# Eight ScalarE activations with a scale each, in place of one VectorE product with a broadcast

### What does this kernel compute?

```python
q, k, v = (split_heads(x @ w + bias) for w, bias in ((wq, bq), (wk, bk), (wv, bv)))
scores = einsum("bhqd,bhkd->bhqk", q, k) * 48 ** -0.5 + adj[:, None]
ctx = einsum("bhij,bhjd->bhid", softmax(scores), v)         # the division by the sums is the place of the change
h = rmsnorm(x + merge_heads(ctx) @ wo + bo, alpha1, gamma1)
ff = silu(h @ w1 + b1) @ w2 + b2
out = layernorm(x + rmsnorm(h + ff, alpha2, gamma2))
```

### What does the change do?

The reciprocal stays on VectorE. The product moves to ScalarE as eight activations per pair of heads, each of 128 partitions by 48 columns, whose scale is one column of the reciprocals. ScalarE runs them in step s behind its exponentials and behind its reads of the banks K, Q, V and S; the waits that stood ahead of the product go with it, and VectorE waits before it writes a slot of the reciprocals again.

```diff
@@ ScalarE
+            def normalise(b, pair, bank):
+                g = group(b, pair)
+                by_head = bank[:].rearrange("p (t h r) -> p t h r", t=QT, h=2)
+                mine = ctx_rows[:, :, 2 * DH * pair:2 * DH * (pair + 1)].rearrange("p t (h r) -> p t h r", h=2)
+                if g == 0:
+                    act.wait_ge(weights_lo[WO], 1)
+                if b:
+                    act.wait_ge(gather_done, DC * b)
+                act.wait_ge(inverse_ready, g + 1)
+                for t in range(QT):
+                    for h in range(2):
+                        last = act.activation(mine[:, t, h, :], by_head[:, t, h, 0:DH], ACT.Copy, scale=inverse[:, g % 2, t, h:h + 1])
+                last.then_inc(normed, 1)
...
+                    if kind == "N":
+                        normalise(b, i, bank)
...
-                read_banks(s, "G")
+                read_banks(s, "GN")
@@ VectorE
             def normalise(b, pair, bank):
                 g = group(b, pair)
                 by_head = bank[:].rearrange("p (t h r) -> p t h r", t=QT, h=2)
-                mine = ctx_rows[:, :, 2 * DH * pair:2 * DH * (pair + 1)].rearrange("p t (h r) -> p t h r", h=2)
                 dve.wait_ge(norm_done, g + 1)
+                if g >= 2:
+                    dve.wait_ge(normed, g - 1)
                 dve.reciprocal(inverse[:, g % 2, :, :], by_head[:, :, :, DH]).then_inc(inverse_ready, 1)
-                if g == 0:
-                    dve.wait_ge(weights_lo[WO], 1)
-                if b:
-                    dve.wait_ge(gather_done, DC * b)
-                dve.wait_ge(inverse_ready, g + 1)
-                dve.tensor_tensor(mine, by_head[:, :, :, 0:DH], inverse[:, g % 2, :, :].unsqueeze(3).broadcast_to([P, QT, 2, DH]),
-                                  ALU.mult).then_inc(normed, 1)
```

### What does the profiler show before the change?

The page is one execution under the profiler, slowest core; times in us unless marked ns, Lnnn a source line. Parts: engine busy times, 40 slices in busy tenths (PEclk is TensorE's granted clock), DMA queues, the critical chain, the costliest instruction groups (busy, mean ns, idle before and its releaser), DMA issues.

```text
span 261.8 us, 3670 instructions; the slowest of 8 cores (256.1 to 261.8 us)
## 1 busy us (share of the span) xinstructions
PE 244.1 (93%) x1283; PEld 182.6 (70%) x1283; DVE 189.8 (73%) x409; ACT 121.0 (46%) x231; POOL 76.2 (29%) x94
## 2 busy tenths in 40 slices
PE   6699899999999998999879999999999999999990
PEld 5576676555566654466535678899999888899990
DVE  3656887986768989798988499987556686537555
ACT  4443468527456565555677846543011133331111
POOL 3000155801010045004654095006753330057000
PEclk9589999999999999799999999999999999999998
DMA  5998310041332171402030432511401104000100
GB/s 147 266 324 245 69 19 1 8 126 19 99 103 59 19 198 29 134 3 60 9 113 21 163 116 69 145 64 16 165 10 36 38 18 145 0 0 3 60 30 30
DMA packets 14274, 20.79 MB, mean 79 GB/s; under 512 B 1454, under 2 KB 10160, under 8 KB 14256
## 3 DMA queue, kind: packets, MB, share of 16 engines
q1 hardware_dynamic: 13628, 18.39, 24.5%
q0 software_dynamic: 624, 2.17, 3.2%
q10 hardware_dynamic: 4, 0.00, 0.0%
HBM read 17.38 MB, written 1.57 MB: 72 GB/s over the span
## 4 chain that ended last, share of the span: by engine, by line
PE 77%; DVE 11%; ACT 5%; issue 3%; DMA 2%; SPq 0%; DVEq 0%
PE fill_ps L924 24%; PE score_ps L924 13%; PE fill_ps L1080 12%; PE score_ps L1014 9%; PE ctx_ps L1080 7%; PE ctx_ps L1028 7%; DVE score_ps L783 4%; DMA x_in<-in_xT_dram 2%; DVE probs L793 2%; ACT probs L651 2%; PE fill_ps L985 1%; PE fill_ps L978 1%; ACT ctx_raw L658 1%; DVE actl L828 1%; PE fill_ps L991 1%
## 5 line engine op out<-in xcount | busy, mean ns | idle before, releaser
L783 DVE CUSTOM_DVE_ANT_0 score_ps<-score_ps,adj_q 128x512 f32<-128x512 f32 x64 | 42.9, 711 | 17.5 <-PE score_ps L1014 17.4
L651 ACT ACTIVATE probs<-probs 128x512 f32<-128x512 f32 x64 | 38.5, 629 | 32.8 <-DVE probs L793 32.7
L793 DVE TENSOR_TENSOR probs<-score_ps,adj_k 128x512 f32<-128x512 f32 x64 | 41.0, 680 | 1.9 <-PE score_ps L1014 1.9
L1028 PE MATMUL ctx_ps<-probs,values 128*64 128x512 f32 x128 | 32.2, 625 | 0.0
L1014 PE MATMUL score_ps<-q_parts,k_parts 49*128 49x512 f32 x192 | 28.6, 402 | 2.2 <-ACT q_parts L629 1.0
L473 POOL TENSOR_TENSOR values<-values,gamma_b 128x384 f32<-128x384 f32 x8 | 8.2, 1020 | 73.7 <-ACT values L618 73.7
L1014 PEld LDWEIGHTS score_ps<-q_parts,k_parts 49*128 49x128 f32 x192 | 17.0, 188 | 8.2 <-DVE probs L793 3.8
L1080 PE MATMUL fill_ps<-w2h,acth 128*128 128x384 f32 x60 | 20.1, 335 | 0.0
L1080 PE MATMUL fill_ps<-w2h,actl 128*128 128x384 f32 x60 | 20.1, 334 | 0.0
L1080 PE MATMUL fill_ps<-w2l,acth 128*128 128x384 f32 x60 | 20.0, 334 | 0.0
L826 DVE CAST acth<-act_f 128x512 fp32r<-128x512 f32 x24 | 11.7, 487 | 11.4 <-ACT act_f L669 11.4
(11 more groups left out here) (165 smaller groups left out, 539.1 us busy)
## 6 DMA issues: line engine op xcount, KB each, us to landing
raw_ff<-in_L_gnn_w_dram SPq DMA_DIRECT2D x12, 384.0 KB, 3.5
adj_q<-in_adj_dram SPq DMA_DIRECT2D x8, 256.0 KB, 5.4
adj_k<-in_adjT_dram SPq DMA_DIRECT2D x8, 256.0 KB, 7.7
x_in<-in_xT_dram SPq DMA_DIRECT2D x6, 256.0 KB, 8.9
x_res<-in_x_dram POOLq DMA_DIRECT2D x2, 768.0 KB, 7.1
x_res<-in_x_dram SPq DMA_DIRECT2D x2, 768.0 KB, 4.4
out_dram<-h_rows SPq DMA_DIRECT2D x8, 192.0 KB, 1.9
k_parts<-k_parts SPq DMA_DIRECT2D x10, 60.0 KB
```

The lines of the kernel that those rows point to most:

```text
L651: act.activation(probs[:, slot, h, :], probs[:, slot, h, :], ACT.Exp).then_inc(exp_done, 1)
L783: dve.tensor_tensor_reduce(out=score_ps[u % 2][h][:], in0=score_ps[u % 2][h][:], in1=adj_q[:, i, :], scale=-1.0, scalar=BIG, op0=ALU.add, ...
L793: dve.tensor_tensor(probs[:, x_no % PROB_SLOTS, h, :], score_ps[u % 2][h][:], adj_k[:, i, :], ALU.add)\
L1028: last = pe.matmul(ctx_ps[HALF * h:HALF * (h + 1), :], values[:, b, kc, HEADS[pair][h], :], probs[:, x_no % PROB_SLOTS, h, :], start=(kc = ...
```

### How long did it take before?

| what | before |
|---|---|
| time, median of 3 runs | 262.97 us (262.08 to 263.15) |
| the profiled execution's own time | 263.56 us |
| its span on the slowest core, core 6 | 261.8 us |
| spans of the eight cores | 256.1 to 261.8 us |
| TensorE busy | 244.1 us, 93% |
| VectorE busy | 189.8 us, 73% |
| ScalarE busy | 121.0 us, 46% |
| GpSimd busy | 76.2 us, 29% |
| chain that ended last | TensorE 77%, VectorE 11%, ScalarE 5%, issue 3%, DMA 2% of the span |
| VectorE busy from 90 to 105 and from 120 to 135 us | 13.16 and 13.33 of 15 us |
| TensorE busy in the same two stretches | 13.62 and 12.73 of 15 us |

### What happened to the run time?

Run time went up by 1.2%.

| what | before | after |
|---|---|---|
| time, median | 262.92 us (262.08 to 263.15, 4 runs) | 265.77 us (265.29 to 266.76, 4 runs) |
| ratio, after to before | | 1.012, 95% interval 1.008 to 1.016 |
| spans of the eight cores | 256.1 to 261.8 us | 259.6 to 263.6 us |

The kernel became slower, by 2.9 us between the medians. Three of the four kernels under the experiments have among ten executions one that was slow as a whole (279.67, 267.47 and 290.01 us); it moves their medians by at most 0.1 us and is left out of the ratios. The page of after, on its slowest core, core 0: first the engines' busy times, then four groups with busy us, mean ns and idle before.

A forecast was written before the change was run, and what follows sets the result against it. TensorE was taken to make up most of the chain of waits, 77% of the span, with VectorE 11%. Minus 1.4 us in attention plus 1.0 at the last pair gave about minus 0.4: 262.6 us, range 260.4 to 264.8.

The forecast's parts named there:

- the term of plus 1.0 us for the last pair: Last pair, among the feed-forward products: contexts come 0.7 to 1.4 us later and TensorE waits that much longer; summed as plus 1.0.
- What slips behind the last pair is mostly absorbed: Feed-forward: weight split and SiLU behind the last pair slip to about 157 and 158 us; three rotating banks absorb most.
- TensorE waits 0.7 to 1.4 us longer for the last pair's contexts: Last pair: contexts there at 156.7 to 157.4 us, 0.7 to 1.4 us later, and TensorE waits that much longer.
- Eight activations take 1.4 to 2.1 us: ScalarE, each pair: about 210 ns per activation, somewhat more for the scale read; 1.4 to 2.1 us, less where they overlap.
- Attention gains 1.2 to 1.6 us: Seven attention steps: two or three removed VectorE products lie in stretches VectorE paces, a gain of 1.2 to 1.6 us.
- Exponentials are hardly delayed in attention: Attention steps: ScalarE would otherwise wait over 2 us for VectorE's next sums, so added activations hardly delay exponentials; nothing counted.
- The strongest way to a slower end: Late SiLU and weight split stall feed-forward products two to three us instead of one, no attention gain: 265 us.

### Why was the prediction wrong?

The prediction was 262.6 us, a loss of 1.0 us at the last pair against a gain of 1.4 us in attention. Measured were 265.77 us against 262.92. The main cause: the last pair's eight activations stand among the products of the feed-forward, ahead of a weight split (the high part that ScalarE makes of a loaded piece of weights) and a SiLU in ScalarE's program. ScalarE waited 2.10 us for the reciprocal and worked 1.65 us before it came to them. With that one pair back on VectorE and seven on ScalarE the kernel took 262.61 us, 0.9985 of before with an interval that holds 1; with that pair alone on ScalarE it took 267.07 us. So the term of plus 1.0 us for the last pair should have been 3.2 us, from 262.61 to 265.77.

- **What slips behind the last pair is mostly absorbed.** This is the step that failed. The prediction saw the weight split and the SiLU slip to about 157 and 158 us and held that "three banks in rotation should absorb most of that". That held for this SiLU: TensorE did not wait for it. It did not hold for the split, 6.5 us after the first SiLU in place of 2.9, which frees the buffer that the next load needs. That load was issued 3.5 us later. ScalarE waited 2.91 us for it ahead of the fifth SiLU, and TensorE, on the core that ended last, 1.0 us for this and a later SiLU; from the first SiLU to the first product of the second feed-forward matrix the cores needed 31.5 us at the median, before 30.4. VectorE's last weight split came 4.0 us later, and with it VectorE's split of the transposed second batch, for which TensorE then waited 1.6 us. From that first product to the end the cores needed 83.7 us at the median, before 82.6, and 85.1 us on the one that ended last. With the activations moved behind the weight split the first of the loads was at its old time, the later ones 0.3 to 1.1 us late, and this last span was back at 82.6 us; the kernel took 263.64 us. The slip was read out, but followed only to the next bank and not to the next load.
- **TensorE waits 0.7 to 1.4 us longer for the last pair's contexts.** Not so in the kernel as changed: on none of its eight cores did TensorE wait for these contexts. VectorE reached the reciprocal 4.8 us after the first SiLU, before 6.3, since GpSimd's half of the weight split, now late, no longer ran beside VectorE's work. With the activations behind the weight split, which so stayed early, the wait was there: 1.59 against 0.53 us, 1.06 more, as sized. The two costs exclude each other in part, and the larger came.
- **Eight activations take 1.4 to 2.1 us.** They took 1.65 us, but the size of one was wrong: 315 ns, not "about 210 ns, and somewhat more". Eight of them one behind another would be 2.5 us; they started 0.18 us apart, and this overlap, which the sum names but does not count, brought the total into the range. The Trainium skill, ScalarE: Activation LUTs, section "What ACT_TABLE_LOAD costs", gives 186 ns and 0.833 ns per element, and 93 ns for each operand read through a pointer, 319 ns for 48 columns by an estimate from it; the trace agrees with 315 ns.
- **Attention gains 1.2 to 1.6 us.** The direction was right and the size was not: 0.2 to 0.3 us between cores of a like clock (on some the granted clock fell to half for 3.4 us there), for 3.9 us (seven products) taken from VectorE. Two or three products, which by their own price are 1.1 to 1.7 us, were taken to be on the path because VectorE was busy 13.2 of 15 us there; in fact VectorE's waits for TensorE's scores grew from 19.4 to 22.9 us.
- **Exponentials are hardly delayed in attention.** That held: with seven pairs on ScalarE the whole time was within its uncertainty of before, and the attention steps were not longer on any core of a like clock.
- **The strongest way to a slower end**, a late SiLU and weight split that stall the feed-forward products, with 265 us, came nearest. Its number did so in part by chance. It has two to three microseconds of stall in the feed-forward products, and there the cores lost 1.1 us. The rest of the loss went over the loads to VectorE's work for the second batch, 1.1 us at the median and 2.5 us on the core that ended last, and that way is not in it.

### What carries over to other kernels?

Before work is moved to an engine with idle time, read what stands behind the insertion in that engine's own program. An idle engine that waits in order for a late input delays everything behind it, here a weight split whose buffer the next load wanted. Follow such a slip through buffers to loads and to the engines they feed, not only to the nearest ring of banks. Here seven of eight insertions stood where the engine would wait anyway and cost nothing that could be measured; the eighth took more than they gave. Moving it behind the weight split took back most of the loss, 263.64 in place of 265.77 us, and leaving it on VectorE all of it, 262.61 us.

### What did the runs show of the hardware?

- VectorE's subtraction of two 128x512 operands (actl) ran 2.22 us while GpSimd split a weight, and 0.69 us without that. Both are the same instruction in VectorE's timeline, in the kernel before on core 6 and in the kernel after on core 0:

```profile
152.97 2.22 DVE L828 TENSOR_TENSOR actl<-act_f,acth 128x512 fp32r<-128x512 f32 x1
```

```profile
151.12 0.69 DVE L838 TENSOR_TENSOR actl<-act_f,acth 128x512 fp32r<-128x512 f32 x1
151.73 0.20 DVE L773 RECIPROCAL inverse<-fill_ps 128x8 f32<-128x8 f32 x1
```

GpSimd's timeline of before on core 6 shows two splits in a row, the second of them beside the slow subtraction; in after the second started only at 154.48:

```profile
150.80 3.84 POOL L367 TENSOR_TENSOR w1l<-raw_ff,w1h 128x768 fp32r<-128x768 f32 x2 [9.04 <-ACT w1h L579]
```

  The Trainium skill, GPSIMD Engine Reference, section "1. Specifications", says that GpSimd shares its interfaces to SBUF with VectorE and contends with VectorE instructions that have two inputs there, as this one has; the trace agrees, with 2.22 against 0.69 us. The cast of one 128x512 operand ahead of it was slower beside a split as well, 1.14 us, where the same cast for the first SiLU, with GpSimd idle, took 0.43.
- TensorE's granted clock fell from full speed to half, 2.4 to 1.2 GHz, for about 3.4 us, on some cores in the attention steps and on some behind TensorE's wait for VectorE's split of the second batch. After, core 0, ahead of, in and behind such a stretch (stretch, length, busy us of TensorE, weight loads, VectorE, ScalarE, GpSimd, then the granted clock):

```profile
101.00:105.00 4.00, 2.72 (x18) 1.53 (x19) 4.00 (x12) 3.00 (x5) 1.20 (x2) 1.00 0.24 42
105.00:108.40 3.40, 3.40 (x12) 1.00 (x10) 1.68 (x3) 1.72 (x3) 0.00 (x0) 0.50 0.73 231
108.50:111.90 3.40, 3.40 (x25) 2.67 (x23) 2.66 (x7) 1.20 (x3) 0.00 (x0) 1.00 0.01 3
```

  TensorE was busy 2.72 of the 4 us ahead of it. The same program had such stretches on some cores and not on others, and the dip ahead of it does not tell them apart. Core 4 of the same execution had the same dip and kept its clock:

```profile
101.00:105.00 4.00, 2.72 (x20) 1.52 (x16) 4.00 (x11) 2.62 (x6) 2.85 (x3) 1.00 0.22 37
...
104.00:108.00 4.00, 3.79 (x22) 1.65 (x22) 3.60 (x9) 3.13 (x6) 0.00 (x0) 1.00 0.56 163
```

  A stretch in attention cost 1.6 to 1.7 us of 112. One among the down products cost 0.9 us in the kernel with only the last pair on ScalarE: from the first down product to the end, without the wait for VectorE's split, two cores with a stretch took 84.3 and 84.4 us and four without one 83.5. Of the cores that waited about 2 us there, two had a stretch and one had none.
